# Transposing the FFN's rows in 32x32 blocks on VectorE instead of on TensorE

**Trace summary.** How to read it: one execution, slowest core, us unless ns; L and a number is a source line. 1 busy time by engine, 2 the same in 40 slices (tenths; PEclk the granted TensorE clock), 3 DMA queues, 4 the chain that set the end, 5 groups by cost and what they waited for, 6 DMA issues and landing times.

```text
span 1032.8 us, 13028 instructions
## 1 busy us (share of the span) xinstructions
PE 1007.9 (98%) x5213; PEld 830.4 (80%) x5213; DVE 659.0 (64%) x830; ACT 312.8 (30%) x468; POOL 235.5 (23%) x181
## 2 busy tenths in 40 slices
PE   4999999999999999999999999999999999999996
PEld 3867678889888888889898788888888888888885
DVE  5966767598543685543858557866686687477622
ACT  2424334132431322422253423413441433143300
POOL 0000000423202122020312033343333323232411
PEclk9999999999999999999999999999999999999998
DMA  9997764765104353033344146646562755464321
GB/s 365 404 332 287 262 229 145 282 233 191 49 8 165 114 204 122 1 117 129 142 156 140 47 153 234 229 145 222 190 213 92 249 171 183 137 228 154 113 79 65
DMA packets 54428, 180.23 MB, mean 175 GB/s; under 512 B 5872, under 2 KB 6432, under 8 KB 54368
## 3 DMA queue, kind: packets, MB, share of 16 engines
q1 hardware_dynamic: 45152, 146.33, 41.4%
q0 software_dynamic: 9072, 33.03, 8.5%
q10 hardware_dynamic: 144, 0.03, 0.0%
HBM read 145.72 MB, written 33.64 MB: 174 GB/s over the span
## 4 chain that ended last, share of the span: by engine, by line
PE 95%; DMA 2%; DVE 1%; SPq 1%; ACT 0%; issue 0%; DVEq 0%; ACTq 0%
PE pairA L1420 8%; PE pairA L1421 8%; PE pairA L1422 8%; PE pairD L1420 7%; PE pairD L1421 7%; PE pairD L1422 7%; PE pairC L1420 7%; PE pairC L1421 7%; PE pairC L1422 7%; PE pairB L1420 6%; PE pairB L1422 6%; PE pairB L1421 6%; DMA w_raw<-in_wqkv 2%; PE pairB L1625 1%; PE pairB L1552 1%; PE pairC L1465 1%
## 5 line engine op out<-in xcount | busy, mean ns | idle before, releaser
L956 POOL TENSOR_TENSOR res<-res,row_bc 128x1024 f32<-128x1024 f32 x32 | 83.7, 2627 | 87.7 <-DMA res<-x_dram 79.0
L943 POOL TENSOR_TENSOR xr<-xr,row_bc 128x1024 f32<-128x1024 f32 x32 | 81.4, 2551 | 90.4 <-DMA xr<-in_x 89.9
L1420 PE MATMUL pairD<-w_hi,h_hi 128*128 128x256 f32 (+1 forms) x256 | 87.0, 340 | 0.0
L1421 PE MATMUL pairD<-w_lo,h_hi 128*128 128x256 f32 (+1 forms) x256 | 86.6, 338 | 0.0
L1422 PE MATMUL pairD<-w_hi,h_lo 128*128 128x256 f32 (+1 forms) x256 | 86.3, 337 | 0.0
L948 POOL DMA_DIRECT2D x_dram<-xr x32 | 18.2, 568 | 259.2 <-DVE xr L1326 259.2
L1117 ACT ACTIVATE w_hi<-w_sum 128x1024 fp32r<-128x1024 f32 x32 | 33.9, 1059 | 118.9 <-DVE w_sum L1370 118.6
L1421 PE MATMUL pairA<-w_lo,h_hi 128*128 128x256 f32 (+1 forms) x192 | 65.0, 338 | 0.0
L1420 PE MATMUL pairA<-w_hi,h_hi 128*128 128x256 f32 (+1 forms) x192 | 64.8, 338 | 0.0
L1422 PE MATMUL pairA<-w_hi,h_lo 128*128 128x256 f32 (+1 forms) x192 | 64.8, 337 | 0.0
L1420 PE MATMUL pairC<-w_hi,h_hi 128*128 128x512 f32 x160 | 63.1, 394 | 0.0
(11 more groups left out here) (358 smaller groups left out, 2551.9 us busy)
## 6 DMA issues: line engine op xcount, KB each, us to landing
wm<-in_wmod SPq DMA_DIRECT2D x40, 512.0 KB, 5.6
xr<-in_x SPq DMA_DIRECT2D x34, 512.0 KB, 3.9
z_cols<-in_x_cols SPq DMA_DIRECT2D x32, 512.0 KB, 6.1
x_dram<-xr POOLq DMA_DIRECT2D x32, 512.0 KB, 3.2
xs<-x_dram SPq DMA_DIRECT2D x32, 512.0 KB, 4.4
w2t<-in_w2t SPq DMA_DIRECT2D x32, 512.0 KB, 4.4
res<-x_dram SPq DMA_DIRECT2D x32, 512.0 KB, 6.4
out_y<-res POOLq DMA_DIRECT2D x31, 512.0 KB, 3.2
```

The costliest lines, as they stand in the source:

```text
L943: nc.gpsimd.tensor_tensor(xt, xt, row_bc[:, :], ALU.add).then_inc(residual_made, 1)
L956: nc.gpsimd.tensor_tensor(rt, rt, row, ALU.add).then_inc(residual2_made, 1)
L1420: nc.tensor.matmul(out, left[0], right[0], start=first, stop=False, skip_group_check=True)
L1421: nc.tensor.matmul(out, left[0], right[1], start=False, stop=False, skip_group_check=True)
```

**Starting point.**

| | before |
|---|---|
| time, median of 3 | 1035.94 us |
| range of the 3 | 1035.78 to 1035.96 us |
| span of the profiled execution | 1032.8 us |
| mean granted TensorE clock | 0.997 |
| TensorE busy | 1007.9 us (98%) |
| VectorE busy | 659.0 us (64%) |
| ScalarE busy | 312.8 us (30%) |
| GpSimd busy | 235.5 us (23%) |
| share of TensorE in the chain that ended last | 95% |
| moved by DMA | 180.23 MB, mean 175 GB/s |

**Reference program.**

```python
mod = (_silu(c) @ wmod).reshape(4, 6, 1, -1)
sa, ca, ga, sb, cb, gb = (mod[:, i] for i in range(6))     # ga and gb are kept away from 0
h = _layernorm(x) * (1 + ca) + sa
x = x + ga * attention(h, Wqkv, bqkv, Wo, bo)              # softmax over 1024 keys, D = 256
h = _layernorm(x) * (1 + cb) + sb
x = x + gb * (h @ weight.T + bias + lora(h))               # viewed as 8 x 512 rows, 3 adapters
```

**Modification.** The step `T` is gone from TensorE. Normalization moves to ScalarE, which then stores the 256 normalized rows to a DRAM tensor `z_dram`; SyncE loads them back so that each quadrant of 32 partitions holds its own share of the features; VectorE transposes each half in 32x32 blocks in place. Scale, shift and splitting read this tile in SBUF. The features of the FFN come out permuted, so the host permutes the FFN weight, LoRA A and two columns' blocks of `wmod` alike. `xs` gets a second buffer, used from group 3 on. Its room comes from `gated`, so `F`'s result is gated in place in PSUM, and its pair is given back after `FA`. The order lists of all engines are made anew around this.

```diff
+        xs_two = [xs, sb("xs_more", [P, 2, H])]
-        gated = sb("gated", [P, 2 * BANK])
...
             else:
-                eng.wait_ge(y_gated, f_no(*i) + 1)
+                eng.wait_ge(y_made, f_no(*i) + 1)
+        def xs_place(n):
+            return n % 2 if n >= SECOND else 0          # SECOND = 3
...
+        def xs_cols(n, half):
+            x = xs_two[xs_place(n)][:, half, :]
+            return x.rearrange("p (g c i) -> p c g i", g=2 * P // QUAD, c=4)      # QUAD = 32
...
                     if n == 0:
                         sp.wait_ge(stat_made, QT * B)
                         sp.wait_ge(z_made, 2 * 4 * B)
+                    elif n == SECOND:
+                        sp.wait_ge(o_done, QT * B)
                     else:
-                        sp.wait_ge(h_turned, 2 * n)
+                        sp.wait_ge(h_lo_made, 2 * xs_before(n) + 2)
...
+                elif what == "LZ":
+                    n = i[0]
+                    at = xs_place(n)
+                    sp.wait_ge(st_z[at], 16 * xs_turn(n))
+                    rows = z_dram[n * 2 * P:(n + 1) * 2 * P, :].rearrange("(g i) (h a f) -> a i h g f", i=QUAD, h=2, a=4)
+                    for a in range(4):
+                        dst = xs_two[at][a * QUAD:(a + 1) * QUAD, :, :].rearrange("p h (g f) -> p h g f", g=2 * P // QUAD)
+                        sp.dma_start(dst, rows[a]).then_inc(ld_z[at], 16)
...
+                elif what == "NM":
+                    n = i[0]
+                    act.wait_ge(nb_made, 2 * n + 2)
+                    at = xs_place(n)
+                    for k in range(2):
+                        act.wait_ge(ld_xs[at][k], 16 * xs_turn(n))
+                        x = xs_two[at][:, k, :]
+                        nc.scalar.activation(x, x, ACT.Identity, bias=nb[:, 1, k:k + 1],
+                                             scale=rstd[:, 1, k:k + 1]).then_inc(x_normed, 1)
+                    act.wait_ge(x_normed, 2 * n + 2)
+                    act.dma_start(z_dram[n * 2 * P:(n + 1) * 2 * P, :].rearrange("(k p) f -> p k f", p=P),
+                                  xs_two[at][:, :, :]).then_inc(st_z[at], 16)
                 elif what == "AF":
                     act.wait_ge(h_turned, 2 * n + half + 1)
+                    x = xs_cols(n, half)
                     for cc in range(4):
-                        part = ps[:, cc * 2 * P:(cc + 1) * 2 * P]
-                        nc.scalar.activation(part, part, ACT.Identity, bias=modT[:, PLACE[SB], b, ct:ct + 1],
+                        nc.scalar.activation(x[:, cc, :, :], x[:, cc, :, :], ACT.Identity, bias=modT[:, PLACE[SB], b, ct:ct + 1],
                                              scale=modT[:, PLACE[CB], b, ct:ct + 1]).then_inc(h_affine, 1)
+                    if b > 0:
+                        act.wait_ge(f_done, f_no(b - 1, j, 1, r) + 1)
+                    elif j > 0:
+                        act.wait_ge(pv_done, 4 * B)
+                    else:
+                        act.wait_ge(k_done, 4 * B)
+                        act.wait_ge(q_done, 4 * B)
+                        act.wait_ge(v_done, 4 * B)
...
-                elif what == "NM":
-                    n = i[0]
-                    dve.wait_ge(rstd_made, 2 * B + n + 1)
-                    for k in range(2):
-                        nc.vector.tensor_scalar(xs[:, k, :], xs[:, k, :], mv[:, k, 0:1], rstd[:, 1, k:k + 1],
-                                                ALU.subtract, ALU.mult).then_inc(x_normed, 1)
+                elif what == "TZ":
+                    n, half = i
+                    at = xs_place(n)
+                    dve.wait_ge(ld_z[at], 16 * 4 * xs_turn(n))
+                    x = xs_two[at][:, half, :]
+                    nc.vector.transpose(x, x).then_inc(h_turned, 1)
...
-            nc.vector.tensor_tensor(gated[:, :]..., ps[:, :]..., gate, ALU.mult).then_inc(y_gated, 1)
+            nc.vector.tensor_tensor(out, out, gate, ALU.mult).then_inc(y_gated, 1)        # out is ps
...
-            nc.vector.tensor_tensor(res[:, slot, :], res[:, slot, :], gated[:, :], ALU.add).then_inc(y_made, 1)
+            nc.vector.tensor_tensor(res[:, slot, :], res[:, slot, :], ps[:, :], ALU.add).then_inc(y_made, 1)
...
-                elif what == "T":
-                    n, half = i
-                    pe.wait_ge(x_normed, 2 * n + 2)
-                    for cc in range(4):
-                        for k in range(2):
-                            ct = 4 * half + cc
-                            last = nc.tensor.transpose(ps[:, (2 * cc + k) * P:(2 * cc + k + 1) * P],
-                                                       xs[:, k, ct * P:(ct + 1) * P], ident)
-                    last.then_inc(h_turned, 1)
...
+    turned = np.arange(H).reshape(2, 4, 4, QUAD).transpose(0, 2, 1, 3).reshape(H)
+    give("w2t", w2[:, turned].reshape(2, BANK, 4, 2, P).transpose(0, 2, 4, 3, 1).reshape(8, P, 2 * BANK))
```

```diff
-    ("K", (3, 1, 0), "C", ("O", 2, 3)), ("T", (0, 0), "B", ("O", 2, 4)), ("T", (0, 1), "D", ("O", 2, 5)),
-    ("K", (3, 1, 1), "C", None), ("V", (3, 1, 0), "A", ("Q", 3, 0)), ("V", (3, 1, 1), "A", None),
-    ("T", (1, 0), "B", ("T", 0, 0)), ("T", (1, 1), "D", ("T", 0, 1)), ("O", (2, 6), "C", ("K", 3, 1)),
+    ("K", (3, 1, 0), "C", ("O", 2, 3)), ("K", (3, 1, 1), "C", None), ("V", (3, 1, 0), "A", ("Q", 3, 0)),
+    ("V", (3, 1, 1), "A", None), ("O", (2, 6), "C", ("K", 3, 1)), ("O", (2, 7), "A", ("V", 3, 1)),
```

More of the change, by code:

```diff
@@ L30 @@
 ROWS = 4
+SECOND = 3
+QUAD = 32
 GA_ROW, BO_ROW, GB_ROW, BIAS_ROW = range(ROWS)
@@ L390 @@
     ("LN", 0, 5), ("LN", 0, 6), ("LN", 0, 7), ("LT", 0, 1, 0), ("LT", 0, 1, 1), ("LT", 0, 1, 2), ("LT", 0, 1, 3),
-    ("LWq", 0, 0), ("LWq", 0, 1), ("Lwm", 1, 0), ("Lwm", 1, 1), ("Lwm", 1, 2), ("Lwm", 1, 3), ("LW", 0),
-    ("LN", 1, 0), ("Lwm", 1, 4), ("Lwm", 1, 5), ("Lwm", 1, 6), ("Lwm", 1, 7), ("LN", 1, 1), ("Lwm", 2, 0),
-    ("Lwm", 2, 1), ("Lwm", 2, 2), ("Lwm", 2, 3), ("LN", 1, 2), ("LT", 1, 0, 0), ("LT", 1, 0, 1), ("LT", 1, 0, 2),
-    ("LT", 1, 0, 3), ("Lwm", 2, 4), ("Lwm", 2, 5), ("LN", 1, 3), ("Lwm", 2, 6), ("Lwm", 2, 7), ("LN", 1, 4),
@@ L395 @@
-    ("Lwm", 3, 0), ("Lwm", 3, 1), ("SW", 1, 0), ("Lwm", 3, 2), ("Lwm", 3, 3), ("LN", 1, 5), ("LBC", 1, 0),
-    ("Lwm", 3, 4), ("Lwm", 3, 5), ("Lwm", 3, 6), ("Lwm", 3, 7), ("LN", 1, 6), ("Lwm", 4, 0), ("Lwm", 4, 1),
-    ("LN", 1, 7), ("RS_", 0), ("Lwm", 4, 2), ("Lwm", 4, 3), ("LN", 2, 0), ("Lwm", 4, 4), ("RS_", 1), ("Lwm", 4, 5),
-    ("SW", 1, 1), ("Lwm", 4, 6), ("Lwm", 4, 7), ("LN", 2, 1), ("LBC", 1, 1), ("Lwm", 5, 0), ("Lwm", 5, 1),
-    ("Lwm", 5, 2), ("Lwm", 5, 3), ("LN", 2, 2), ("Lwm", 5, 4), ("Lwm", 5, 5), ("LN", 2, 3), ("Lwm", 5, 6),
[14 rows of a table removed]
@@ L414 @@
-    ("LW2", 1, 0), ("LRES", 0, 1, 0, 0), ("LW2", 1, 1), ("LRES", 0, 1, 0, 1), ("LRES", 0, 0, 1, 0),
[10 rows of a table removed]
-    ("LRES", 3, 0, 1, 0), ("LRES", 3, 0, 1, 1), ("LRES", 3, 1, 1, 0), ("LRES", 3, 1, 1, 1),
+    ("LWq", 0, 0), ("LWq", 0, 1), ("Lwm", 1, 0), ("Lwm", 1, 1), ("Lwm", 1, 2), ("Lwm", 1, 3), ("LW", 0), ("LN", 1, 0),
+    ("Lwm", 1, 4), ("Lwm", 1, 5), ("Lwm", 1, 6), ("Lwm", 1, 7), ("LN", 1, 1), ("Lwm", 2, 0), ("Lwm", 2, 1),
+    ("Lwm", 2, 2), ("Lwm", 2, 3), ("LN", 1, 2), ("LT", 1, 0, 0), ("LT", 1, 0, 1), ("LT", 1, 0, 2), ("LT", 1, 0, 3),
@@ new lines @@
+    ("Lwm", 2, 4), ("Lwm", 2, 5), ("LN", 1, 3), ("Lwm", 2, 6), ("Lwm", 2, 7), ("LN", 1, 4), ("Lwm", 3, 0),
+    ("Lwm", 3, 1), ("SW", 1, 0), ("Lwm", 3, 2), ("Lwm", 3, 3), ("LN", 1, 5), ("LBC", 1, 0), ("Lwm", 3, 4),
+    ("Lwm", 3, 5), ("Lwm", 3, 6), ("Lwm", 3, 7), ("LN", 1, 6), ("Lwm", 4, 0), ("Lwm", 4, 1), ("LN", 1, 7), ("RS_", 0),
+    ("Lwm", 4, 2), ("Lwm", 4, 3), ("LN", 2, 0), ("Lwm", 4, 4), ("RS_", 1), ("Lwm", 4, 5), ("SW", 1, 1), ("Lwm", 4, 6),
+    ("Lwm", 4, 7), ("LN", 2, 1), ("LBC", 1, 1), ("Lwm", 5, 0), ("Lwm", 5, 1), ("Lwm", 5, 2), ("Lwm", 5, 3),
@@ new lines @@
+    ("LN", 2, 2), ("Lwm", 5, 4), ("Lwm", 5, 5), ("LN", 2, 3), ("Lwm", 5, 6), ("Lwm", 5, 7), ("LN", 2, 4),
[23 rows of a table added]
+    ("LZ", 13), ("LRES", 3, 0, 0, 0), ("LRES", 3, 0, 0, 1), ("LX", 14), ("LRES", 2, 1, 1, 0), ("LRES", 2, 1, 1, 1),
+    ("LW2", 3, 2), ("LW2", 3, 3), ("LX", 15), ("LR2", 3), ("LZ", 14), ("LW2", 3, 4), ("LW2", 3, 5),
+    ("LRES", 3, 0, 1, 0), ("LG2", 3), ("LRES", 3, 0, 1, 1), ("LZ", 15), ("LW2", 3, 6), ("LW2", 3, 7),
+    ("LRES", 3, 1, 0, 0), ("LRES", 3, 1, 0, 1), ("LRES", 3, 1, 1, 0), ("LRES", 3, 1, 1, 1),
@@ L462, in sem @@
             return ctx.enter_context(nc.semaphore(name))
+        z_dram = nc.dram_tensor("z_dram", [B * S, H], F32, kind="Internal").ap()
         x1_dram = nc.dram_tensor("x1_dram", [B * S, H], F32, kind="Internal").ap()
@@ L492, in build_block @@
         rstd = sb("rstd", [P, 2, 2])
-        power = sb("power", [P, 4])
-        eps = sb("eps", [P, 4])
+        fixed = sb("fixed", [P, 8])
+        power, minus = fixed[:, 0:4], fixed[:, 4:6]
+        eps_nb = sb("eps_nb", [P, 8])
+        eps, nb = eps_nb[:, 0:4], eps_nb[:, 4:8].rearrange("p (s k) -> p s k", s=2)
```

(72 more changed lines are left out.)

**Forecast.** TensorE was taken to bound the kernel: 1035.9 us less 27.8 us of transposes gives 1008.1 us, and 3 us given back for weak places gives the predicted 1011.0 us. Range 1006.0 to 1023.0 us.

**Effect.** Change in run time: +2.9%.

The changed kernel takes 1066.41 us (median of 4 runs, 1063.63 to 1067.16) against 1035.86 us of the kernel before on the same chip. The ratio is 1.0291, with a 95% interval of 1.0277 to 1.0306: it is slower by 30.6 us, where 1011.0 us had been forecast.

The account below looks back on a forecast made before the run.

Parts of the forecast that it names:

- TensorE bounds the kernel, and 27.8 us of transposes leave its path: TensorE's queue: busy 49.38 of 50 and 100.00 of 100 us; 32 bursts of eight transposes, 0.87 us each, come off the time.
- the forecast had put 3 us: Allowance given back for the FFN's start, batch 3's softmax without filler transposes, and the PSUM pair held through the addition.
- A block transpose costs about what other passes of VectorE cost, and the normalization fits on ScalarE: VectorE swaps 32 normalizations for 32 block transposes; ScalarE gains about 34 us where it was busy 33.68 of 100 us.
- The 1.7 us: FFN product's PSUM pair: held through the addition, 1.7 us longer.
- A group needs some 30 us from load to split halves, so two buffers, 44 us a turn, cover it in the steady stretch: FFN groups of 256 rows: matmuls last 22 us each, so two buffers hide the estimated 30 us chain.
- the forecast's terms: Group's chain: about 5 us load, 5 statistics and normalization, 4 store, 5 to 10 reload, 10 transposes, scaling and halves.
- The strongest way to a slower kernel: Block transpose or reload several times its size: chain above 44 us, TensorE waits, about 1044 us; chance of slower 0.06.
- the 5 to 10 us assumed: Reload of a group's normalized rows from DRAM in 512-byte pieces: 5 to 10 us.
- the 4 us assumed: Store of a group's normalized rows to DRAM: about 4 us.

**Why the prediction was wrong.**

**TensorE bounds the kernel, and 27.8 us of transposes leave its path.** Right. With store and reload left out, everything else of the change in place, the kernel took 1017.2 us; with both kept but cut to 16 numbers a row, 1015.2 us, 20 us faster than before. (The forecast's own sum is 0.1 us off: 1035.9 less 27.8 plus 3 is 1011.1 us.) The missing 7 us to 1008.1 us show in the latter's trace as short new waits of TensorE near the softmax of batch 3 and the FFN's first weights, 7.5 us together. For them, and for the PSUM pair held longer, the forecast had put 3 us.

**A block transpose costs about what other passes of VectorE cost, and the normalization fits on ScalarE.** Right: 1.23 us for 128x1024, ScalarE 43.3 us busier in all, and VectorE no busier than before. The pair is held through an addition of 1.22 us, not 1.7 us. The 1.7 us were a mean misread as the time of each: the median before was 1.225 us already.

**A group needs some 30 us from load to split halves, so two buffers, 44 us a turn, cover it in the steady stretch.** This is the step that failed. It took the transfers near the times that they had in the kernel before, and left out that store and reload crowd the other transfers and each other and stand in ordered queues. No group of the changed kernel took less than 37.3 us from the issue of its load to its last split half, and from the fourth group on none took less than 38.6 us. Up to the second transpose alone these thirteen groups took 40.0 us on average (from the starts of the loads and the ends of the transposes in the trace), where the forecast's terms, with 2.5 us for the two transposes, give 21.5 to 26.5 us. With the trip cut to 16 numbers a row it was 33.7 us, so the terms were too small even without the bytes, but there TensorE stayed full.

In the changed kernel the two buffers of rows are refilled the moment they come free; the second one is first loaded at 636.0 us and its seventh and last group is split at 1000.5 us. SyncE's first load into it:

```profile
636.01 2.92 SPq L848 DMA_DIRECT2D xs_more<-x_dram  x2
```

VectorE's last split of a group in that buffer:

```profile
999.10 1.42 DVE L1325 TENSOR_TENSOR h_lo<-xs_more,h_hi 128x1024 fp32r<-128x1024 f32 x1 [1.89 <-ACT h_hi L1098]
```

That is 364.5 us for 7 turns, 52.1 us a turn in place of 44. With the trip cut to 16 numbers a row, the same span runs from 633.0 to 949.8 us, 45.3 us a turn, and TensorE is full. The 6.8 us a turn, seven times, are 47.6 of the 51.2 us between the two kernels. This is the kernel's longer time counted in turns; that the groups need 6.2 us longer up to the second transpose shows where most of it arises.

**The main cause of the measured outcome is the bytes of the trip through DRAM: 1 MB out and 1 MB back for each group of 256 rows, 33.5 MB in all.** They cost 51.2 us, more than twice the 20 us that the change brings without them. That the trip exists, as two transfers in series with a wait at each end, costs nothing measurable when the transfers are tiny: 1015.2 us with all waits and hardly any bytes, 1017.2 us with neither. The 51.2 us come in three parts, each from its own run:

| what is added to the change without its trip's bytes | time | step |
|---|---|---|
| nothing (waits kept, 16 numbers a row) | 1015.2 us | |
| the same bytes copied beside the work, nobody waits | 1029.9 us | +14.7 us |
| SyncE waits for the copied store before it issues the next copy | 1043.0 us | +13.1 us |
| the real store and reload, VectorE waits for it | 1066.4 us | +23.4 us |

The border between the first two steps is uncertain by some us, as the ten runs of the second row range from 1024.9 to 1035.8 us.

The first part is crowding: with the bytes beside the work the DMA engines are 0.77 busy between 700 and 800 us, against 0.58 with the trip cut to 16 numbers a row, and the FFN weights land in 6.7 us, against 5.4. In the changed kernel it is 0.80, and 7.0 us for the weights. The Trainium skill has this in "DMA: Bandwidth & Descriptors", section "Issuing engines are not separate DMA queues": transfers started from different engines end up on the same 16 DMA engines and interleave. The trace agrees: the added stores were issued from ScalarE, and GpSimd's stores into `x1_dram` went from 3.2 us before to 4.3 us, SyncE's loads of weights from 4.4 to 7.0 us.

The other two parts are queues that stand still. SyncE issued nothing from 655.1 to 666.3 us while it waited for a store, with four loads of the residual behind that wait. GpSimd, and behind it the addition that frees a PSUM pair, had to wait for these loads, and TensorE waited 8.99 us for the pair. VectorE stood 56.8 us in all before its transposes until reloads landed, against 2.8 us with the trip cut to 16 numbers a row. One stand, of 7.92 us until 903.2 us, held back the sum of the next FFN weights, and TensorE waited 10.76 us for these weights, its longest wait. The Trainium skill says, in "TensorE: Matmul & The Clock Gate", section "Architectural detail: the array is 16× 32×32, not 1× 128×128", that VectorE and ScalarE are strict FIFO; the trace agrees for VectorE, as that sum had both of its sources by 898.4 us and ran only behind the transpose, at 904.3 us.

The kernel before bears the same bytes far better: with them copied beside its work it took 1040.7 us, 4.9 us more, and TensorE stayed full between 700 and 800 us with the DMA engines at 0.82. The changed kernel itself had TensorE full between 800 and 900 us with the DMA engines at 0.86. So it's not the load on the DMA engines by itself that costs. That it is how soon after its issue each transfer is wanted is the likely reason, but no run varied that alone.

**The strongest way to a slower kernel** was named, with a chance of 6 in 100: a transpose or a reload of several times its size, a turn above 44 us, TensorE waiting some 3 us in each of 12 later groups, 1044 us. The turn above 44 us came. But TensorE waited long in a few places (10.8, 9.0 and 8.0 us) instead of a little in each group, and nothing was several times its size: the reload took 10.6 and 11.6 us from its first issue to its last landing in the two places followed (666.3 to 677.0 us, 891.6 to 903.1 us), little above the 5 to 10 us assumed, and the store 5.5 or 8.6 us at the median, against the 4 us assumed. What added to them were the waits in the queues. With the rows sent back in pieces of 4 KB rather than 512 B the kernel took 1056.5 us, so the short pieces are 9.9 us.

**A term that the forecast lacked altogether is the clock.** TensorE's busy time fell by 15.8 us and not by 27.8. Busy time by stretch of the changed kernel, around its longest wait (columns: stretch, us, then TensorE matmul, weight load, VectorE, ScalarE, GpSimd busy, granted clock, DMA share, GB/s):

```profile
904.00:913.00 9.00, 0.00 (x0) 0.00 (x0) 9.00 (x6) 4.08 (x6) 7.95 (x3) 0.68 0.81 213
913.00:925.00 12.00, 11.53 (x42) 9.23 (x43) 6.24 (x6) 0.00 (x0) 1.49 (x2) 0.81 0.83 226
925.00:940.00 15.00, 15.00 (x66) 12.12 (x65) 6.74 (x6) 8.10 (x13) 0.72 (x1) 1.00 0.39 142
```

After a wait in which TensorE did nothing at all, the clock granted is between its levels of 1.2 and 2.4 GHz on average (0.81), and back at 2.4 GHz (1.00) in the stretch behind: 42 matmuls in 12 us against 66 in 15 us. One by one they followed 0.43 us apart up to 917.4 us and 0.23 us apart from then on. The changed kernel has nine waits of 2 us or more from 560 us on; the 12.0 us of added busy time are put down to the clock behind them, and come on top of the 48.3 us of idle time. Some 3.4 us of the 12.0 are there with the trip cut to 16 numbers a row as well (983.5 us busy).

What stays open: how much of the 23.4 us is VectorE's waiting as such and how much is that the real transfers go between DRAM and SBUF where the stand-ins went from DRAM to DRAM. And whether orders made for these transfer times would win part of it back wasn't tried.

**What to carry to other kernels.**

Before moving work from a full engine to another by way of DRAM, ask what the bytes do to the transfers that are already there, and take the chain's length from landing times under that load, not from the quiet kernel. In a kernel of fixed orders a late transfer can hold up more than its own user: look what stands behind its wait in that queue, first of all whatever frees a PSUM pair or issues other loads. Two cheap tests separate the causes: keep all waits and cut the bytes, then move the bytes and drop the waits.

**What the runs showed of the hardware.**

- VectorE's addition of a 128x1024 tile into the residual took 1225 ns at the median and up to 3412 ns with both operands in SBUF (1692 ns on average), and 1204 to 1223 ns with the product read from PSUM. Long passes over two SBUF operands fell together with additions on GpSimd: 5.65 us for two passes from 907.7 us beside them, 2.36 us for the same two from 663.8 us without. Between 904.3 and 907.8 us two additions with a PSUM operand and a block transpose took 1.18 to 1.23 us each beside the same GpSimd work.
- A block transpose of 128x1024 float32 in place in SBUF took 1.20 to 1.25 us, as much as an ordinary pass over two operands.
- With the DMA engines busy at 0.87 (294 GB/s) TensorE lost nothing between 800 and 900 us, with the bytes copied beside the work; at 0.80 in the changed kernel it lost 12 us in 100 between 700 and 800 us, and at 0.86 in its next 100 us nothing. The share alone doesn't tell whether transfers bind.
- SyncE needed 0.63 us at the median to issue a reload of 256 KB in 512-byte pieces and 0.43 us in 4 KB pieces.
